# Early inversions spread over their whole steps, and bf16 picks and moved ScalarE work in the expert half of an adaLN block

## The chip, the cores and the metric

The kernel runs on one core of a Trainium2 chip. The time is device microseconds of one execution, and less is better. TensorE is PE in the rows (PEld are its weight loads), VectorE is DVE, ScalarE is ACT, GpSimd is POOL, and SyncE (SP) issues the DMAs.

## The reference

One transformer block with adaptive layer norms, 4 sequences of 1024 rows, 128 wide. Its attention solves a triangular system instead of multiplying by the probabilities; its feed-forward half adds a dense gated part and a layer of 2048 tiny experts that are picked by product keys.

```python
probs = softmax(q k^T * scale + causal_mask)          # 16 heads of 8
L = eye(s) - tril(probs, -1)
A = solve_triangular(L, diagonal(probs)[..., None] * v, lower=True)
x = x + ga * (A @ Wd.T + bd)
h = layernorm(x) * (1 + cb) + sb
sx, ix = top_k(sim[0], 8);  sy, iy = top_k(sim[1], 8)  # 4 heads, 128 keys a side
scores, pk = top_k(sx[:, None] + sy[None, :], 8)       # of the 64 sums
indices = take(ix * 128 + iy, pk)
w = silu(h . down_embed[indices]) * softmax(scores)
x = x + gb * (silu(h Wg.T) * (h Wu.T) @ Wd.T + sum(w * up_embed[indices]))
```

## The kernel before

Each engine has a program of its own, written out by hand, and the engines meet at counting semaphores. There is no scheduler: what stands behind a waiting instruction on an engine waits as well.

**Attention half.** A step is one block of 128 rows of two of the four sequences, so there are 16 steps, and block i has the steps 2i and 2i+1. PE makes score chunks, ScalarE their exponentials (`exponents`), GpSimd masks the diagonal ones and they go through DRAM into `xb`; `weighted_sums` adds what is known of the right side, and `sums_back` turns the sums, which ScalarE copies out (`r_evac`). `begin_inverse` (DVE) waits for that, inverts the denominators and signals GpSimd, whose `scaled` (L552) scales `xb`. `inverse` then inverts the 32 x 32 diagonal tiles in the buffer `zb`, 31 steps of one multiplication (L1274, into `tb`) and one addition (L1279), 62 instructions (NOPS). `turn_inverse` (L1287) transposes the result into `vt`. Seven pieces follow, called groups: PE's `multiply_inverse` (L915, the solve) and `add_known` (L925) in turn, with ScalarE's copies (`solved`) and DVE's `next_rows` (L1295, L1297) between them. GpSimd's `clear_inverse` resets `zb` for the next step once `turn_inverse` is done.

What stands where is set by a numbered list of slots. A slot holds at most one score chunk; the first six steps have EXTRA empty slots at their end. `jobs_at` spreads the units of the row maxima for the next step (PE L846 and L851, DVE L1231, all through one PSUM tile) over the slots of a step, `groups_at` says where the seven groups go, `begin_at` and `inv_at` where an inversion begins and how many of its operations a slot takes (the quota). In a slot DVE does maxima, then `next_rows`, then the operations of the inversion, between which further maxima may stand. Early steps are those for which `block_of(ss + 1) <= 2`, that is the inversions 0 to 4.

**Expert half.** Eight turns i, each of 128 rows of all four sequences. In a turn `one_hots` (DVE, L1408 to L1416) makes one-hot matrices in bf16, PE's `spread` (L1014) turns them into weights, `weigh` (DVE, L1427) multiplies them into the gated expert values `su`, and `expert_sum` (PE, L1025) adds them up. Between these stands the work for turn i+1: attention output (`attention_out`, PE L941 to L947, DVE from L1303), layer norm (`normed`, DVE; `turn_normed`, PE L953), dense gates, queries, similarities, the best keys, `selection` (DVE) and the expert gates (PE L1000, 16 chunks through two halves of one PSUM tile, ScalarE's Silu L700 after each). `selection` finds the eight best sums and their places, then picks the key numbers by comparing places with 0 to 7 (`oh`, fp32), multiplying and reducing. ScalarE's `selection` does the exponential of the scores behind the 16 copies. A Silu and an Exp need different tables, which an ACT_TABLE_LOAD brings in.

## Time and profile before

| | |
|---|---|
| median of 3 runs | 2177.54 us (2174.32 to 2178.51) |
| the profiled execution | 2178.26 us |
| its span, first to last instruction | 2176.2 us |
| busy: DVE, PE, ACT, POOL | 1641.2, 1554.8, 546.9, 163.8 us |
| mean granted clock of PE | 0.691 of 2.4 GHz |

The profile is one execution. Starts are microseconds from the start of the span. "Idle before" is how long the engine did nothing ahead of an instruction, and the name behind the arrow is the instruction that ended the wait. A line number is that of the kernel before. The granted clock is 1.00 at 2.4 GHz and 0.50 at 1.2 GHz.

### The profile page before, as it was taken

The page shows a single profiled execution, that of the slowest core. Times are in us where ns is not written, and L with a number is a line of the kernel's source. Part 1 is how long each engine was busy: PE and PEld are TensorE (multiplying, and loading weights), DVE is VectorE, ACT ScalarE, POOL GpSimd, SP SyncE. Part 2 cuts the span into 40 slices and gives each one's busy share as a digit, 9 for nine tenths or more (in the row PEclk, how much of TensorE's full clock was granted, in tenths as well). Part 3 has the DMA queues.
Part 4 walks back from the last instruction along what each step waited for, and adds up shares of the span by engine and source line. Part 5 has one row for each costly group of instructions (what it writes and reads, how often), then busy time and mean ns, then how long its engine had stood idle before and what let it go on. Part 6 is the DMA issues. An engine that isn't in the chain of part 4 may idle for free.

```text
span 2176.2 us, 49870 instructions
## 1 busy us (share of the span) xinstructions
PE 1554.8 (71%) x21856; PEld 1057.2 (49%) x21856; DVE 1641.2 (75%) x3738; ACT 546.9 (25%) x787; POOL 163.8 (8%) x137
## 2 busy tenths in 40 slices
PE   5852566667867777778778788577696876869676
PEld 4432344334535445445445356346464554646456
DVE  5963777887686786776776854688888989888886
ACT  2001122221322332323333444121212212122220
POOL 1001111110011001100110101000000000000000
PEclk9765555655555655655655766678797978879787
DMA  4587222230220220120202203100000000000000
GB/s 142 116 171 131 57 57 57 57 57 9 58 49 29 38 55 24 38 50 9 50 28 31 48 4 99 30 1 1 6 6 1 6 1 6 2 6 6 1 6 6
DMA packets 130498, 84.30 MB, mean 39 GB/s; under 512 B 100711, under 2 KB 118249, under 8 KB 125801
## 3 DMA queue, kind: packets, MB, share of 16 engines
q1 hardware_dynamic: 130280, 81.11, 16.8%
q8 instruction: 172, 2.82, 0.6%
q14 instruction: 46, 0.37, 0.1%
HBM read 31.54 MB, written 49.28 MB: 37 GB/s over the span
## 4 chain that ended last, share of the span: by engine, by line
DVE 45%; PE 32%; issue 12%; SPq 4%; POOL 2%; DMA 2%; ACT 1%; ACTq 0%; DVEq 0%; POOLq 0%
DVE mraw L1231 10%; DVE zb L1279 7%; DVE tb L1274 7%; PE pb L1000 5%; PE pb L1025 4%; PE pb L1014 3%; DVE r L1416 3%; PE pb L895 3%; PE pb L846 2%; PE pb L915 2%; DVE iv L1343 2%; DVE hoty L1412 2%; PE pb L925 2%; POOL cst L552 2%; PE pb L992 2%
## 5 line engine op out<-in xcount | busy, mean ns | idle before, releaser
L1231 DVE TENSOR_REDUCE mraw<-pb 128x2 f32<-128x1024 f32 (+3 forms) x304 | 354.4, 1166 | 155.7 <-PE pb L851 111.8
L846 PE MATMUL pb<-kall,qa 48*128 48x512 bf16 (+3 forms) x768 | 164.3, 466 | 231.0 <-DVE mraw L1231 198.1
L631 ACT ACTIVATE et<-pb 128x1024 f32<-128x1024 f32 x224 | 228.3, 1023 | 309.5 <-PE pb L862 308.0
L1274 DVE TENSOR_TENSOR tb<-cst,zb 128x31 f32<-128x31 f32 (+15 forms) x496 | 195.3, 394 | 73.9 <-POOL cst L552 61.3
L1279 DVE TENSOR_TENSOR zb<-zb,tb 128x31 f32<-128x31 f32 (+15 forms) x496 | 195.7, 395 | 13.5
L895 PE MATMUL pb<-et,a_all 128*9 128x128 f32 x3584 | 201.8, 364 | 2.5 <-ACT et L631 1.9
L846 PEld LDWEIGHTS pb<-kall,qa 48*128 48x128 bf16 x768 | 37.9, 109 | 293.1 <-DVE mraw L1231 249.1
L1014 PE MATMUL pb<-r,hoty 128*128 128x64 bf16 x3072 | 123.2, 207 | 65.9 <-DVE r L1416 54.0
L862 PE MATMUL pb<-qm,kall 50*128 50x128 bf16 x2304 | 157.3, 279 | 0.7 <-ACT ed L631 0.7
L1014 PEld LDWEIGHTS pb<-r,hoty 128*128 128x128 bf16 x3072 | 117.9, 107 | 76.8 <-DVE r L1416 56.9
L1025 PE MATMUL pb<-up_s,su 128*128 128x128 f32 x1024 | 134.0, 288 | 0.0
L1427 DVE TENSOR_TENSOR su<-su,pb 128x512 f32<-128x512 f32 x128 | 87.2, 681 | 56.2 <-PE pb L1014 55.3
L700 ACT ACTIVATE su<-pb 128x512 f32<-128x512 f32 x128 | 76.4, 597 | 210.9 <-PE pb L1000 210.9
L862 PEld LDWEIGHTS pb<-qm,kall 50*128 50x128 bf16 x2304 | 97.9, 119 | 60.2 <-issue 51.2
L1025 PEld LDWEIGHTS pb<-up_s,su 128*128 128x128 f32 x1024 | 125.8, 201 | 0.0
L895 PEld LDWEIGHTS pb<-et,a_all 128*9 128x9 f32 x3584 | 93.7, 108 | 63.8 <-issue 33.0
L1000 PE MATMUL pb<-h2T,down_s 128*128 128x512 f32 x256 | 120.0, 626 | 6.4 <-ACT su L700 6.4
L1416 DVE TENSOR_TENSOR r<-hotx,w 128x2048 bf16<-128x2048 bf16 x96 | 113.6, 1218 | 0.0
L545 POOL TENSOR_SCALAR_AFFINE_SELECT ed<-ed 128x2048 f32<-128x2048 f32 x32 | 67.8, 2121 | 593.9 <-ACT ed L631 593.9
L915 PE MATMUL pb<-rr,vt 32*32 32x8 f32 x3072 | 88.5, 195 | 22.0 <-DVE rr L1297 21.6
L631 ACT ACTIVATE ed<-pb 128x1024 f32<-128x1024 f32 x64 | 64.9, 1023 | 152.7 <-PE pb L862 152.5
L915 PEld LDWEIGHTS pb<-rr,vt 32*32 32x32 f32 x3072 | 84.4, 149 | 37.0 <-issue 36.8
(187 smaller groups left out, 2259.1 us busy)
## 6 DMA issues: line engine op xcount, KB each, us to landing
ed_d<-ed SPq DMA_DIRECT2D x32, 1024.0 KB, 4.5
cst<-ed_d SPq DMA_DIRECT2D x128, 64.0 KB, 5.1
qs_d<-qkp SPq DMA_DIRECT2D x48, 128.0 KB, 2.4
ks_d<-qkp SPq DMA_DIRECT2D x48, 128.0 KB, 2.4
qa<-qs_d SPq DMA_DIRECT2D x64, 96.0 KB, 2.6
kall<-ks_d SPq DMA_DIRECT2D x8, 672.0 KB, 22.4
xin<-L_attn_hidden_states SPq DMA_DIRECT2D x4, 512.0 KB, 8.0
out<-xs SPq DMA_DIRECT2D x8, 256.0 KB, 2.2
```

Of the source, the lines that this page charges most:

```text
L631: nc.scalar.activation(dst, src, ACT.Exp, scale=SCALE).then_inc(s["exp_done"], 1)
L846: last = mm(place, qa[64 * hh:64 * hh + KR, par, bb, g0 + m, :], kall[64 * hh:64 * hh + KR, batch(s_, bb), g0 + m, c0:c0 + w], start=True, ...
L862: last = mm(to[:, k * P:(k + 1) * P], kall[64 * hh:64 * hh + KR + 2, batch(s_, bb), g2, j * P:(j + 1) * P], qm[64 * hh:64 * hh + KR + 2, p ...
L895: last = mm(rT[32 * q:32 * q + HD + 1, h // 4, :], lhs, rhs, start=(s_, bb, q) not in started, stop=True, skip_group_check=True)
L915: last = mm(px[tile_of(c, h % 2), bb, h, :], vt[rows, bb * H + h, :], right, start=True, stop=True, skip_group_check=True)
L1000: mm(pb[0][:, (c % 2) * 512:(c % 2) * 512 + 512], down_s[:, c, :], hx, start=True, stop=True).then_inc(s["su_ps"], 1)
L1014: last = mm(spread_w(q)[:, j].rearrange("p c g -> p (c g)"), hoty[:, n % 2, at, :], r4[:, part, n % 2, at, :, :].rearrange("p c g -> p (c ...
L1025: last = mm(acc(i)[:, t, :], su[:, c, t, :], up_s[:, c, :], start=False, stop=True, skip_group_check=True)
L1231: V.reduce_max(mraw[:, bb, :, g0:g0 + count, c0 // 512], pb[0][:, :].rearrange("p (e n) -> p e n", e=2)[:, :, 0:count * w].rearrange("p e ...
L1274: V.tensor_tensor(tb[:, 0:u, 0:w], xb[:, par, j:j + 1, u:].broadcast_to([P, u, w]), zb[:, 0:u, j:j + 1].broadcast_to([P, u, w]), ALU.mult) ...
L1279: V.tensor_tensor(zb[:, 0:u, u:], zb[:, 0:u, u:], tb[:, 0:u, 0:w], ALU.add).then_inc(s["dve"], 1)
L1416: V.tensor_tensor(r4[:, part, m % 2, :, :, :], hotx[:, :, :, :], w4[:, part, mine, :].unsqueeze(2).broadcast_to(shape), ALU.mult).then_inc ...
```

## The change

In the attention half, for the inversions 0 to 4: `zb` becomes two buffers, used by turns, so that `clear_inverse` waits for the inversion before the last one. `begin_inverse` of a step moves to the end of the slot in which the sums are known, and the operations of the inversion start one slot later and are spread up to the slot in which the next step's sums are known, with a smaller quota. EXTRA grows from 8 to 10. The groups follow the end of the inversion as before, so that they now stand behind the next `begin_inverse` or just ahead of it. Later inversions keep their rule.

In the expert half: the picks work on bf16 tiles that are laid out with the eight candidates outermost (`picked`, `iotap`), and three additions take the place of the reduction. ScalarE writes the key numbers out to that shape (`indices_spread`, two copies, ahead of the expert gates). ScalarE's exponential moves from behind the 16 copies to between the fourth and the fifth. PE's `turn_normed` moves from ahead of the spread of the second sequence to behind its second quarter.

```diff
-zb = sb("zb", [P, NB, NB], at=att)
+zb = sb("zb", [P, 2, NB, NB], at=att)
...
-pabf = sb("pabf", [P, 2, B * RH * TOPK], at=ffn)
+pabf = sb("pabf", [P, 2, B * RH * TOPK], BF16, at=ffn)
+ivr = sb("ivr", [P, 2, TOPK, B * RH * TOPK], BF16, at=ffn)
+picked = sb("picked", [P, TOPK, B * RH * TOPK], BF16, at=ffn)
+iotap = sb("iotap", [P, TOPK, B * RH * TOPK], BF16, at=ffn)
...
-EXTRA = 8
+EXTRA = 10
...
-begin_at, inv_at, groups_at = {}, {}, [[] for _ in range(LAST + 1)]
+begin_at, begin_behind, inv_at, groups_at = {}, {}, {}, [[] for _ in range(LAST + 1)]
+def known_at(ss):
+    return next(g_ for g_ in range(LAST) if (ss, 1) in back_at[g_]) + 1
 at = 0
 for ss in range(STEPS - 1):
-    at = max(at, next(g_ for g_ in range(LAST) if (ss, 1) in back_at[g_]) + 1)
-    begin_at[at] = ss
-    if block_of(ss + 1) <= 2:
-        room = first[ss + 1] + len(chunks_of(ss + 1)) - at
-        quota = -(-NOPS // room)
+    early = block_of(ss + 1) <= 2
+    if early:
+        begin_behind[known_at(ss)] = ss
+        at = max(at, known_at(ss) + 1)
+        quota = -(-NOPS // (known_at(ss + 1) + 1 - at))
     else:
+        at = max(at, known_at(ss))
+        begin_at[at] = ss
         quota = 3 if block_of(ss + 1) > 3 else 4
     left = NOPS
-    if ss + 2 == STEPS:
-        latest = LAST
-    elif block_of(ss + 1) <= 2:
-        latest = first[ss + 2] - 1
-    else:
-        latest = slot(ss + 2, 0, 2 * block_of(ss + 2))
+    latest = LAST if ss + 2 == STEPS else slot(ss + 2, 0, 2 * block_of(ss + 2))
...
     def clear_inverse(ss):
-        if ss:
-            g.wait_ge(s["z_ready"], ss)
-        lk(nc.gpsimd.memset(zb[:, :, :], 0.0))
-        nc.gpsimd.memset(zb[:, :, :].rearrange("p k i -> p (k i)")[:, 0:NB * NB:NB + 1], 1.0).then_inc(s["zb_ready"], 1)
+        if ss >= 2:
+            g.wait_ge(s["z_ready"], ss - 1)
+        lk(nc.gpsimd.memset(zb[:, ss % 2, :, :], 0.0))
+        nc.gpsimd.memset(zb[:, ss % 2, :, :].rearrange("p k i -> p (k i)")[:, 0:NB * NB:NB + 1], 1.0).then_inc(s["zb_ready"], 1)
...
-    def selection(i):
+    def indices_spread(i):
+        a.wait_ge(s["ivf_ready"], i + 1)
+        for q in range(2):
+            nc.scalar.activation(ivr[:, q, :, :].rearrange("p a (m k) -> p a m k", k=TOPK),
+                                 ivf[:, q].rearrange("p m a -> p a m").unsqueeze(3).broadcast_to([P, TOPK, B * RH, TOPK]), ACT.Copy).then_inc(s["ivr_ready"], 1)
+    def exponentials(i):
-    def expert_gates(i):
+    def expert_gates(i, cs=range(NCH)):
-        for c in range(NCH):
+        for c in cs:
...
             queries(i + 1)
-            expert_gates(i + 1)
-            selection(i + 1)
+            indices_spread(i + 1)
+            expert_gates(i + 1, range(4))
+            exponentials(i + 1)
+            expert_gates(i + 1, range(4, NCH))
...
+    def normed_and_sum(i, more):
+        if more:
+            turn_normed(i + 1)
+            yield
+        yield from expert_sum(i, 0)
...
         run(spread(i, 0))
-        if more:
-            turn_normed(i + 1)
-        between(spread(i, 1), expert_sum(i, 0))
+        between(spread(i, 1), normed_and_sum(i, more))
             gates(i + 1)
...
-                            zb[:, 0:u, j:j + 1].broadcast_to([P, u, w]), ALU.mult).then_inc(s["dve"], 1)
+                            zb[:, par, 0:u, j:j + 1].broadcast_to([P, u, w]), ALU.mult).then_inc(s["dve"], 1)
-            V.tensor_tensor(zb[:, 0:u, u:], zb[:, 0:u, u:], tb[:, 0:u, 0:w], ALU.add).then_inc(s["dve"], 1)
+            V.tensor_tensor(zb[:, par, 0:u, u:], zb[:, par, 0:u, u:], tb[:, 0:u, 0:w], ALU.add).then_inc(s["dve"], 1)
...
-        V.transpose(vt[:, :, :].rearrange("p m i -> p i m"), zb[:, :, :].rearrange("p k i -> p i k")).then_inc(s["z_ready"], 1)
+        V.transpose(vt[:, :, :].rearrange("p m i -> p i m"), zb[:, ss % 2, :, :].rearrange("p k i -> p i k")).then_inc(s["z_ready"], 1)
...
         lk(V.tensor_tensor(allsc, svx, svy, ALU.add))
-        lk(V.tensor_copy(ivf[:, :, :, :].rearrange("p q t k -> p (q t k)"), iv[:, :, :, :, :].rearrange("p q t h k -> p (q t h k)")))
+        if i:
+            v.wait_ge(s["ivr_ready"], 2 * i)
+        V.tensor_copy(ivf[:, :, :, :].rearrange("p q t k -> p (q t k)"), iv[:, :, :, :, :].rearrange("p q t h k -> p (q t h k)")).then_inc(s["ivf_ready"], 1)
...
         for q in range(2):
-            lk(V.tensor_tensor(oh, pabf[:, q, :].unsqueeze(2).broadcast_to([P, TH * TOPK, TOPK]),
-                               cst[:, C_IOTA:C_IOTA + TOPK].unsqueeze(1).broadcast_to([P, TH * TOPK, TOPK]), ALU.is_equal))
-            o4 = oh.rearrange("p (m k) a -> p m k a", k=TOPK)
-            lk(V.tensor_tensor(o4, o4, ivf[:, q].unsqueeze(2).broadcast_to([P, TH, TOPK, TOPK]), ALU.mult))
-            lk(V.reduce_sum(sel[:, q, :], oh, AX.X))
+            lk(V.tensor_tensor(picked[:, :, :], pabf[:, q:q + 1, :].broadcast_to([P, TOPK, TH * TOPK]), iotap[:, :, :], ALU.is_equal))
+            v.wait_ge(s["ivr_ready"], 2 * i + q + 1)
+            lk(V.tensor_tensor(picked[:, :, :], picked[:, :, :], ivr[:, q, :, :], ALU.mult))
+            lk(V.tensor_tensor(picked[:, 0:4, :], picked[:, 0:4, :], picked[:, 4:8, :], ALU.add))
+            lk(V.tensor_tensor(picked[:, 0:2, :], picked[:, 0:2, :], picked[:, 2:4, :], ALU.add))
+            lk(V.tensor_tensor(sel[:, q, :], picked[:, 0, :], picked[:, 1, :], ALU.add))
             yield
...
     for k in prologue:
         max_job(k, nothing)
-    work = nothing
+    work = {ss: inverse(ss) for ss in range(STEPS - 1)}
-        if g_ in begin_at:
-            work = inverse(begin_at[g_])
...
             if g_ in inv_at:
                 ss, count = inv_at[g_]
                 for _ in range(count):
-                    next(work)
+                    next(work[ss])
-                if inv_at.get(g_ + 1, (None, 0))[0] != ss:
-                    turn_inverse(ss)
+            if g_ in begin_behind:
+                begin_inverse(begin_behind[g_])
+            if g_ in inv_at and inv_at.get(g_ + 1, (None, 0))[0] != inv_at[g_][0]:
+                turn_inverse(inv_at[g_][0])
...
+    lk(V.tensor_copy(iotap[:, :, :], cst[:, C_IOTA:C_IOTA + TOPK].unsqueeze(2).broadcast_to([P, TOPK, B * RH * TOPK])))
     run(selection(0))
```

The order of the instructions shows it at three places. First DVE round the second early inversion, from its last operations to the first of the third. Before:

```order
L1274 TENSOR_TENSOR tb<-cst,zb 128x31
L1279 TENSOR_TENSOR zb<-zb,tb 128x31
L1287 STREAM_TRANSPOSE vt<-zb 128x32x32
L1231 TENSOR_REDUCE mraw<-pb 128x2x2
L1295 TENSOR_TENSOR rr<-pb,rdn 32x16x8 x2
L1297 TENSOR_TENSOR rr<-rr,rn 32x256
L1231 TENSOR_REDUCE mraw<-pb 128x2x2
L1295 TENSOR_TENSOR rr<-pb,rdn 32x16x8 x2
L1297 TENSOR_TENSOR rr<-rr,rn 32x256
L1260 RECIPROCAL rdn<-rsb 128x32
L1262 STREAM_TRANSPOSE rdb<-rdn 128x32
L1274 TENSOR_TENSOR tb<-cst,zb 128x31
```

The same place of DVE with the change:

```order
L1291 TENSOR_TENSOR tb<-cst,zb 128x31
L1296 TENSOR_TENSOR zb<-zb,tb 128x31
L1304 STREAM_TRANSPOSE vt<-zb 128x32x32
L1248 TENSOR_REDUCE mraw<-pb 128x2x2
L1312 TENSOR_TENSOR rr<-pb,rdn 32x16x8 x2
L1314 TENSOR_TENSOR rr<-rr,rn 32x256
L1277 RECIPROCAL rdn<-rsb 128x32
L1279 STREAM_TRANSPOSE rdb<-rdn 128x32
L1248 TENSOR_REDUCE mraw<-pb 128x2x2
L1291 TENSOR_TENSOR tb<-cst,zb 128x31
```

With the change (line numbers are 17 higher here), one `next_rows` (the two `rr` rows) stands ahead of `begin_inverse` (RECIPROCAL and the transposition into `rdb`) where two stood, and one maximum follows it ahead of the first multiplication.

Then PE in the first turn of the expert half, from the spread of the first two sequences to the dense gates, before:

```order
L1014 MATMUL pb<-r,hoty 128x64 x96
L953 MATMUL pb<-cst,h 128x128 x4
L1014 MATMUL pb<-r,hoty 128x64 x48
L1025 MATMUL pb<-up_s,su 128x128 x8
L1014 MATMUL pb<-r,hoty 128x64 x48
L1025 MATMUL pb<-up_s,su 128x128 x8
L962 MATMUL pb<-h2T,wT 128x512
```

The same place of PE with the change:

```order
L1026 MATMUL pb<-r,hoty 128x64 x144
L965 MATMUL pb<-cst,h 128x128 x4
L1026 MATMUL pb<-r,hoty 128x64 x48
L1037 MATMUL pb<-up_s,su 128x128 x16
L974 MATMUL pb<-h2T,wT 128x512
```

The 4 matmuls of `turn_normed` (`pb<-cst,h`) stood behind 96 spread matmuls, all of the first sequence, and stand behind 144, half of the second sequence's included; the two halves of `expert_sum` (`up_s,su`) are now together.

Last ScalarE in the same turn, from the dense gates to the attention copy, before:

```order
L683 ACT_TABLE_LOAD
L683 ACTIVATE sgt<-pb 128x512 x4
L688 ACTIVATE qT<-pb 128x512 x4
L700 ACTIVATE su<-pb 128x512 x16
L692 ACT_TABLE_LOAD
L692 ACTIVATE wex<-wsub 128x128
L668 ACTIVATE sgt<-a_all 128x512
```

The same place of ScalarE with the change:

```order
L686 ACT_TABLE_LOAD
L686 ACTIVATE sgt<-pb 128x512 x4
L691 ACTIVATE qT<-pb 128x512 x4
L696 ACTIVATE ivr<-ivf 128x1024 x2
L709 ACTIVATE su<-pb 128x512 x4
L701 ACT_TABLE_LOAD
L701 ACTIVATE wex<-wsub 128x128
L709 ACT_TABLE_LOAD
L709 ACTIVATE su<-pb 128x512 x12
L671 ACTIVATE sgt<-a_all 128x512
```

The two `ivr` copies are new and stand ahead of the 16 `su` copies; the exponential stands behind four of these and has a table load on each side, where it had one ahead of it.

## Rows read from the trace of the kernel before

**Rows 1.** Part 4 of the page: the chain that ended last, shares by engine.
```profile
DVE 45%; PE 32%; issue 12%; SPq 4%; POOL 2%; DMA 2%; ACT 1%; ACTq 0%; DVEq 0%; POOLq 0%
```

**Rows 2.** Windows, five gaps: us; busy PE, PEld, DVE, ACT, POOL; clock; DMA.
```profile
241.10:259.60 18.50, 16.60 (x400) 13.59 (x400) 7.02 (x15) 2.73 (x9) 3.53 (x4) 0.59 0.45 31
302.40:321.40 19.00, 16.64 (x399) 13.93 (x401) 5.05 (x12) 2.84 (x9) 3.56 (x4) 0.55 0.01 3
364.40:382.60 18.20, 15.90 (x396) 12.80 (x384) 6.51 (x14) 2.84 (x9) 3.54 (x4) 0.59 0.01 3
428.80:446.50 17.70, 16.93 (x478) 13.72 (x474) 7.40 (x14) 4.88 (x11) 3.61 (x4) 0.64 0.02 4
491.90:514.00 22.10, 21.34 (x480) 15.99 (x479) 8.68 (x13) 4.88 (x11) 3.53 (x4) 0.50 0.01 2
```

**Rows 3.** Timeline of the second gap: start, us, engine, line, operation [idle before, releaser].
```profile
307.17 1.88 PE L925 MATMUL pb<-a_all,ed 32*32 32x8 f32 x64
...
312.11 1.92 PE L872 MATMUL pb<-cst,rts 128*128 128x36 f32 x8
...
318.06 0.35 DVE L1260 RECIPROCAL rdn<-rsb 128x32 f32<-128x32 f32 x1
...
318.94 2.34 POOL L552 TENSOR_TENSOR cst<-cst,rdb 128x1024 f32<-128x1024 f32 x1 [15.28 <-DVEq L1264]
...
321.38 0.54 DVE L1274 TENSOR_TENSOR tb<-cst,zb 128x31 f32<-128x31 f32 x1 [2.61 <-POOL cst L552]
```

**Rows 4.** Windows: one turn of the expert half, columns as in rows 2.
```profile
1909.50:2005.00 95.50, 72.97 (x701) 53.54 (x700) 81.69 (x231) 20.38 (x32) 0.00 (x0) 0.84 0.01 4
```

**Rows 5.** Timeline, same turn: the normed rows' transposition, PE and DVE.
```profile
1950.72 2.08 PE L953 MATMUL pb<-cst,h 128*128 128x128 f32 x8 [8.62 <-DVE h L1323]
...
1954.11 0.69 DVE L1427 TENSOR_TENSOR su<-su,pb 128x512 f32<-128x512 f32 x1 [3.45 <-PE pb L1014]
...
1965.08 0.69 DVE L1328 TENSOR_TENSOR cst<-sgt,pb 128x512 f32<-128x512 f32 x1 [1.02 <-ACT sgt L683]
```

**Rows 6.** Timeline, same turn: DVE through the selection and one-hots.
```profile
1910.64 0.29 DVE L1362 TENSOR_TENSOR wsub<-scs 128x128 f32<-128x128 f32 x1
...
1913.02 1.23 DVE L1369 TENSOR_TENSOR grid<-pabf,cst 128x1024 f32<-128x1024 f32 x1
...
1923.97 0.28 DVE L1380 TENSOR_REDUCE wsum<-wex 128x16 f32<-128x128 f32 x1 [2.59 <-ACT wex L692]
...
1928.91 1.23 DVE L1408 TENSOR_TENSOR hotx<-ix,iotac 128x2048 bf16<-128x2048 bf16 x1 [0.21 <-DVE w L1397]
...
1930.17 2.29 DVE L1412 TENSOR_TENSOR hoty<-iy,iotab 128x4096 bf16<-128x4096 bf16 x1
```

**Rows 7.** Timeline, same turn: PE's expert gates and ScalarE's end of them.
```profile
1906.97 14.64 PE L1000 MATMUL pb<-h2T,down_s 128*128 128x512 f32 x32
...
1908.10 0.60 ACT L700 ACTIVATE su<-pb 128x512 f32<-128x512 f32 x1 [25.00 <-PE pb L1000]
...
1922.26 1.28 ACT L692 ACT_TABLE_LOAD   x1
...
1923.56 0.31 ACT L692 ACTIVATE wex<-wsub 128x128 f32<-128x128 f32 x1
...
1924.44 1.16 PE L941 MATMUL pb<-cst,sgt 128*128 128x128 f32 x8 [2.83 <-ACT sgt L668]
```

**Rows 8.** Timeline, same turn: the end of attention_out on PE, DVE's next step.
```profile
1930.47 0.50 PE L947 MATMUL pb<-bdp,onesb 1*128 1x128 bf16 x3
...
1935.79 0.68 DVE L1303 TENSOR_TENSOR sgt<-pb,mod 128x512 f32<-128x512 f32 x1
```

**Rows 9.** Windows round two idle stretches of PE, columns as in rows 2.
```profile
1894.00:1895.00 1.00, 0.00 (x0) 0.00 (x0) 1.00 (x9) 0.00 (x0) 0.00 (x0) 0.90 0.00 0
...
1896.00:1901.00 5.00, 5.00 (x30) 4.78 (x31) 4.97 (x31) 0.00 (x0) 0.00 (x0) 0.50 0.01 2
...
1921.60:1924.40 2.80, 0.01 (x1) 0.00 (x0) 0.39 (x2) 2.71 (x4) 0.00 (x0) 1.00 0.00 0
```

More of the change, by code:

```diff
@@ L116, in adaln_block @@
             "ac_ready", "at_ps", "at_sb", "y_ps", "h2_ready", "var2", "sd2", "h2T_ps", "h2T_sb", "gu_ps", "sg", "act",
-            "mlp_ps", "q_ps", "q_sb", "sim_ps", "sim_red", "sub_ready", "ex_ready",
+            "mlp_ps", "q_ps", "q_sb", "sim_ps", "sim_red", "sub_ready", "ex_ready", "ivf_ready", "ivr_ready",
             "hot_y", "r_ready", "w_ps", "g_ready", "su_ps", "su_sb", "acc_ps", "out_ready", "out_st",
@@ L241, in adaln_block @@
         allsc = grid[:, :].rearrange("p (m a c) -> p m a c", a=TOPK, c=TOPK)
-        oh = grid[:, :].rearrange("p (m a) -> p m a", a=TOPK)
         def block_of(s_):
@@ L721, in _ @@
             solved(STEPS - 1, 3)
-            selection(0)
+            indices_spread(0)
+            exponentials(0)
             expert_gates(0)
```

## The prediction

> **What bounds the kernel now.** First the chain of waits: VectorE (DVE) holds 45% of it and TensorE (PE) 32% [rows 1], so the question in each stage is which of the two the other waits for. The program has an attention half (to about 1434 us) and an expert half of eight turns, and the change touches the start of the one and all of the other.
>
> In the attention half I looked at DVE between the end of one inversion (its last instruction is the transposition into vt, which ends where each window of [rows 2] begins) and the first multiplication of the next. There are five such gaps in the steps that the change re-plans, one a step. Their lengths add up to 95.5 us, and DVE is busy for 34.7 of them, so 60.8 us are idle, while PE is busy for 87.4 [rows 2]. So these gaps are PE's: the solve of the step just inverted, its add_known pieces (1.88 us each) and the sums of the next step stand in one queue, and begin_inverse waits for the last of the sums. After it GpSimd scales xb, 2.34 us, with DVE standing still for 2.61 [rows 3].
>
> In the expert half I read one turn: 95.5 us, DVE busy 81.7, PE 73.0 [rows 4]. DVE's idle time sits in a few places. Two matter here: 3.45 us behind the normed rows, where the first weighing waits for spread matmuls that stand behind turn_normed in PE's queue [rows 5], and 2.59 us in the selection, where DVE waits for ScalarE's exponential, which stands behind all 16 expert gates and a table load [rows 6, 7].
>
> **The change, part by part.**
>
> *Early inversions.* No DVE work goes away; the 62 operations of an inversion are put where the gaps were. What is left of a gap, taking the end of the vt transposition as T: in the second gap PE does the first solve (1.88) and the sums' way back (1.92) [rows 3], ScalarE's copy follows, and add_known (1.88) ends about T+5.8; DVE's next_rows then ends near T+6.9, begin_inverse near T+7.6, GpSimd's 2.34 and the hand-overs bring the first multiplication to about T+10.5, against 19.0 before. DVE has about 4 us of its own work in that time (two maxima, next_rows, begin_inverse), so some 6.4 us stay idle where 13.9 were: 7.5 gained. The first and fourth gaps have the way back ahead of the solve; there I get T+6.5, about 2 and 4 us idle for 11.5 and 10.3. In the fifth, begin_inverse follows the transposition at once: T+3.6, 3 idle for 13.4. The third is like the second but its turn job stands behind PE's sums, and I keep 7 idle for 11.7. That is 9.5 + 7.5 + 4.7 + 6.3 + 10.4 = 38 us. Not all stays. The solves are moved behind begin_inverse, onto slots that also hold a maximum unit, where PE needs about 1.9 + 1.0 us a slot and DVE's three or four operations and the maximum some 2.3 to 3. In the third, fourth and fifth periods the turn job now waits for PE's sums, some 3 us each, and slots with three operations instead of four cover less of a unit's round trip, about 1.5 us a period. I take 14 us off: **24 us**. Bounds: 61 if all idle time went, and 8 if PE is the limit throughout and only the GpSimd wait and some maxima are covered.
>
> The second zb buffer lets GpSimd clear it long before; that costs nothing, as GpSimd then stands idle. The twelve added slots hold no scores and cost no instruction. The xb loads for a step still start at its mask and, in the gap that is tightest (the first), would arrive about as the first multiplication can start; that is a microsecond, inside the 14.
>
> *Selection.* Before: six passes over 1024 fp32 elements, 1.23 us and a gap of 0.03 each [rows 6], 7.55 us. After, for each of two q: two bf16 passes over 1024, adds over 512 and 256, and one over 128 that writes fp32. No row has these. The nearest: 2048 bf16 elements take 1.23, 4096 take 2.29 [rows 6], so 0.52 us for 1024 more and 0.17 fixed: 0.69, 0.69, 0.43, 0.30 and at most 0.29 for the last. With gaps 2.55 for a q, 5.1 for both, 2.45 saved. If the new access patterns ran at the fp32 price they would cost about 0.5 more than before; I take the bf16 row, since the same engine and operations stand in it. The exponential comes earlier by far, so the 2.59 go as well: DVE could be 5.0 us earlier at the end of the selection.
>
> PE does not follow that far. ScalarE now does the exponential between its fourth and fifth gate copies: the first starts at 1908.10 and the fourth ends near 1911.4 [rows 7], the scores are ready at 1910.93 [rows 6], then a load of 1.28, 0.31 for the exponential, 1.28 back [rows 7], 2.9 us. PE's gates need 14.64 us for 16 chunks, 0.92 each, the copies 0.60 [rows 7], and PE runs at most two chunks ahead, so its seventh waits 2.5 us and the last copy ends at 1924.6 instead of 1922.25. The attention copy behind it starts 0.85 later than before (it used to stand behind the exponential), and PE's attention_out ends at 1931.8 instead of 1930.97. DVE's next step on it was at 1935.79 [rows 8]. By its own work DVE would reach it at 1930.8; it must wait to 1931.85. So 3.95 us of the 5.0 are gained, and PE sets it.
>
> The Trainium skill's page "ScalarE: Activation LUTs", section "What ACT_TABLE_LOAD costs", gives about 2.66 us for a switch of table set, 1.28 of it the load and the rest a drain, and says to batch by set, which this change gives up. The trace shows the 1.28 and no drain: the exponential starts 0.02 us after the load's end [rows 7]. By the page's figure the hold would be 5.6 us, attention_out 2.7 later, and the turn's gain 1.2.
>
> PE's granted clock can take some of it. After about 2 us of idleness in front of 1895 it stood at the lower level, 1.2 GHz, and five busy microseconds were done at it; another idle stretch, of 2.8 us, was still granted 2.4 GHz to its end [rows 9]. The 2.5 us stall lies between. A fall costs half of about five microseconds, 2.5; on the other side attention_out now starts after a shorter pause and may keep the higher level. I take 3.7 us a turn, bounds 1.3 and 5.0. Seven turns have a selection for the next: **26 us**. ScalarE's two index copies, 1024 elements each, cost at most 1.2 us each by the gate copies' 0.60 for 512; they fall in the 25.00 us in which ScalarE stood idle ahead of its first gate copy [rows 7]. Their input, the cast indices, is ready ahead of the 32 searches that DVE makes before the scores. I count them as hidden; what ran into the first gate copy would push PE's gates back by as much. The iotap table is one copy on DVE's path to the first selection: 0.7 us lost, once.
>
> *The normed transposition* (PE's turn_normed). It moves behind the first two quarters of the second spread. Those need only the one-hots, ready when DVE starts on the normed rows, so PE does them in the 2.8 us at the end of the 8.62 in which it stood idle [rows 5]. DVE's 3.45 us go: they are PE's 2.08 for the transposition and one quarter, 1.37. But from there PE sets the pace up to the gates, for which DVE already waits about a microsecond apiece [rows 5]. Two quarters, some 2.7 us, leave its queue, so the gates come about 2.5 us earlier, and DVE waits the other 0.9 at the first of them. Gain 2.5 a turn, bounds 0 and 3.45, seven turns: **17.5 us**.
>
> Sum: 24 + 26 + 17.5 - 0.7 = 67 us. The profiled execution took 2178.3 us (span 2176.2 and 2.1 around it), the median is 0.8 lower: **2111 us**.
>
> **The rivals.** *The early half gives little:* PE's near-full gaps [rows 2] mean that it only moves the wait from DVE's begin to its maxima. Then 8 instead of 24: 2127. For it: PE is 92% busy there; against: PE's queue holds two or three solves ahead of the sums in each gap, which the new order puts behind them. *The early half gives more:* PE's solves hide well, 40 us: 2095. *ScalarE's detour costs more:* a longer hold at the table loads or a fall of the clock in every turn leaves 1.3 us a turn: 2128. The skill's table rule above would come out here; by the row it is the less likely. *The picks do not get cheaper* (the change does not do what it says): DVE is 2.1 us earlier instead of 5.0, and 7 x 1.6 = 11 us are missing: 2122. *Slower:* the stall puts PE at 1.2 GHz and it stays there through the gates, because ScalarE's hold keeps it waiting. Sixteen chunks at 1.83 us end 14.6 us later, DVE's attention step comes 8.3 us later instead of 3.95 earlier, less 2.5: 5.8 us lost a turn, 41 in seven, against 24 gained: 2195. It decides from about 11 of 16 chunks at the lower level; against it stands that the clock came back after five busy microseconds [rows 9].
>
> **How the numbers follow.** Forecast (2100 to 2122) 0.55; little in the early half 0.15; ScalarE's detour 0.10, both of these (2144) 0.03; more in the early half 0.10; picks 0.03; slower 0.04. The range 2091 to 2136 takes in all but the last of these and the pair. Differences under 0.2% could not be told from no change. Faster 0.95, same 0.01, slower 0.04.
>
> **What would show it.** In the early half: transposition to first multiplication near 4 to 11 us instead of 18 to 22; DVE about 85% busy between 205 us and the fifth begin_inverse, which should come some 25 us earlier. If DVE then waits for maxima of PE, the little rival is right. In the expert half: picks of about 0.69 us; no DVE wait at wsum; a DVE wait of about one microsecond at the attention step; a PE pause of 2.5 us after the sixth chunk, and its clock behind it; no wait at the weighing behind the normed rows; turns of about 89 us.

## The result and the profile after

The changed kernel takes 2096.70 us (median of 4 runs, 2095.09 to 2099.86); the kernel before took 2175.93 us beside it (4 runs, 2172.43 to 2178.51). The ratio is 0.9643, 95% interval 0.9618 to 0.9667. The profiled execution is 2099.86 us with a span of 2098.1, 78.1 us shorter than before.

Where the 78 us came from is read off four marks on VectorE: the first begin_inverse, the first one-hots of the expert half, those of the last turn, and the end.

| from, to | before, us | after, us | less |
|---|---|---|---|
| start to the first begin_inverse | 179.9 | 176.5 | 3.4 |
| to the first one-hots | 1271.1 | 1241.1 | 30.0 |
| to the last one-hots (seven turns) | 669.0 | 626.3 | 42.7 |
| to the end of the span | 56.2 | 54.1 | 2.0 |

The differences are taken ahead of rounding. The first row is no gain by itself: the first multiplication behind that begin_inverse starts at 205.1 us for 205.2. Counted from this multiplication, the first one-hots come after 1212.5 us instead of 1245.8, so the early half is worth 33.3 us.

The chain that ended last, by engine (the page's part 4, which answers to [rows 1]): TensorE and VectorE hold less of it, and issue, DMA and SyncE's queue more.

```profile
DVE 35%; PE 28%; issue 19%; DMA 6%; SPq 6%; ACT 3%; POOL 3%; DVEq 0%; POOLq 0%
```

**The early half.** The first five rows are the five gaps of [rows 2] in the kernel after, from the end of the transposition into vt to the first multiplication of the next inversion; the last is the stretch from there to the seventh begin_inverse. Columns as in rows 2.

```profile
241.98:248.12 6.14, 5.86 (x144) 4.56 (x144) 3.85 (x9) 0.55 (x2) 3.17 (x3) 0.50 0.24 14
291.99:302.12 10.13, 9.06 (x229) 8.26 (x231) 3.84 (x7) 1.40 (x5) 2.43 (x2) 0.50 0.01 3
346.37:357.27 10.90, 10.26 (x233) 8.49 (x235) 4.29 (x8) 1.40 (x5) 2.43 (x2) 0.50 0.01 2
407.36:413.16 5.80, 5.28 (x136) 4.11 (x136) 2.35 (x7) 0.56 (x2) 4.24 (x4) 0.50 0.02 6
466.49:469.65 3.16, 3.02 (x80) 2.40 (x82) 0.40 (x2) 0.56 (x2) 2.44 (x2) 0.50 0.02 5
469.65:565.45 95.80, 76.41 (x1394) 48.76 (x1391) 66.42 (x122) 25.54 (x39) 6.90 (x7) 0.52 0.15 38
```

The same last stretch of the kernel before:

```profile
514.02:599.34 85.32, 63.02 (x1076) 38.26 (x1074) 61.99 (x114) 24.32 (x35) 7.02 (x7) 0.56 0.20 42
```

The gaps are 36.1 us long instead of 95.5, and VectorE (third busy time) is idle for 21.4 us of them instead of 61: 39.6 us less. The last row shows what is given back: it is 10.5 us longer than before, as the solves of the fifth inversion now stand in it (TensorE busy 76.4 for 63.0 us), and VectorE is idle in it for 29.4 us instead of 23.3.

**The expert half.** One turn as a window, for [rows 4]: 88.8 us for 95.5, at a mean clock of 0.88 for 0.84.

```profile
1846.90:1935.70 88.80, 72.48 (x703) 52.09 (x702) 79.20 (x235) 23.37 (x35) 0.00 (x0) 0.88 0.02 4
```

These are VectorE's waits in six turns, from the second one-hots to the last, in the view of the waits: the engine, tile and line that waited, whom for, us in total, times, the longest. Before (569.9 us, VectorE busy for 490.4):

```profile
DVE su L1427 <- PE pb L1014: 39.4, 12, 3.5
DVE cst L1328 <- ACT sgt L683: 18.4, 18, 1.5
DVE wsum L1380 <- ACT wex L692: 11.9, 5, 2.6
```

After (532.7 us, busy for 475.0):

```profile
DVE cst L1345 <- ACT sgt L686: 21.1, 24, 1.0
DVE su L1447 <- PE pb L1026: 18.7, 6, 3.1
DVE sgt L1320 <- PE pb L959: 7.3, 6, 1.3
```

The balance closes: 15.4 us of work, 20.7 us of waiting for spread weights (su) and 11.9 for the exponential (wsum) are gone; 2.7 us at the dense gates (cst) and 7.3 at the attention step (sgt) are new. That is 38.0 less, and the six turns are 37.3 shorter.

The work is the picks. One q, VectorE, times of the kernel after (start, us):

```profile
1855.45 0.69 DVE L1388 TENSOR_TENSOR picked<-pabf,iotap 128x1024 bf16<-128x1024 bf16 x1
1856.18 0.69 DVE L1390 TENSOR_TENSOR picked<-picked,ivr 128x1024 bf16<-128x1024 bf16 x1
1856.90 0.43 DVE L1391 TENSOR_TENSOR picked<-picked 128x512 bf16<-128x512 bf16 x1
1857.36 0.29 DVE L1392 TENSOR_TENSOR picked<-picked 128x256 bf16<-128x256 bf16 x1
1857.69 0.29 DVE L1393 TENSOR_TENSOR sel<-picked 128x128 f32<-128x128 bf16 x1
```

They take the place of the 1.23 us passes of [rows 6]. ScalarE and TensorE in the same turn, from the timeline:

```profile
1847.79 2.00 ACT L696 ACTIVATE ivr<-ivf 128x1024 bf16<-128x1024 f32 x2 [22.16 <-DVE ivf L1372]
...
1852.97 1.28 ACT L701 ACT_TABLE_LOAD   x1
1854.26 0.31 ACT L701 ACTIVATE wex<-wsub 128x128 f32<-128x128 f32 x1
1854.59 1.28 ACT L709 ACT_TABLE_LOAD   x1
...
1846.88 1.88 PE L1012 MATMUL pb<-h2T,down_s 128*128 128x512 f32 x4
1850.33 3.80 PE L1012 MATMUL pb<-h2T,down_s 128*128 128x512 f32 x8 [1.57 <-ACT su L709]
1856.53 5.90 PE L1012 MATMUL pb<-h2T,down_s 128*128 128x512 f32 x9 [2.40 <-ACT su L709]
...
1874.61 0.69 DVE L1320 TENSOR_TENSOR sgt<-pb,mod 128x512 f32<-128x512 f32 x1 [1.29 <-PE pb L959]
```

TensorE pauses twice in the expert gates: 1.57 us, because the two index copies run into the first gate copy, and 2.40 us for the exponential between its two table loads. The granted clock (the number behind the five busy times) round these places, in windows of the kernel after; the first is the similarities and the dense half at the turn's end, then the second pause, the gates behind it, attention_out, and the normed transposition:

```profile
1838.00:1846.00 8.00, 7.46 (x73) 7.34 (x74) 7.93 (x51) 0.00 (x0) 0.00 (x0) 1.00 0.01 2
1854.00:1857.00 3.00, 0.59 (x2) 0.30 (x2) 2.83 (x7) 2.93 (x5) 0.00 (x0) 1.00 0.30 90
1858.00:1861.00 3.00, 3.00 (x5) 1.07 (x4) 2.78 (x7) 0.89 (x2) 0.00 (x0) 0.51 0.00 0
1872.00:1877.00 5.00, 5.00 (x60) 3.96 (x58) 3.61 (x9) 0.00 (x0) 0.00 (x0) 0.50 0.02 3
1886.00:1893.00 7.00, 6.14 (x105) 5.97 (x105) 6.86 (x12) 1.31 (x2) 0.00 (x0) 0.59 0.01 2
```

Two things differ from before. The fall at the turn's end, where five microseconds were done at 1.2 GHz [rows 9], is gone, though the same pause of TensorE stands ahead of the last similarities; and there is a new one in the gates, behind the second pause. TensorE's last similarities and VectorE's sum of the best scores, before:

```profile
1896.00 2.08 PE L981 MATMUL pb<-wT,qT 64*128 64x128 f32 x16 [3.07 <-DVE iv L1343]
...
1903.66 1.23 DVE L1352 TENSOR_TENSOR grid<-sv 128x1024 f32<-128x1024 f32 x1
```

And after:

```profile
1838.54 1.16 PE L993 MATMUL pb<-wT,qT 64*128 64x128 f32 x16 [3.07 <-DVE iv L1360]
...
1846.20 1.23 DVE L1369 TENSOR_TENSOR grid<-sv 128x1024 f32<-128x1024 f32 x1
```

The gates begin 3.31 us behind that sum before (1906.97 in [rows 7]) and 0.68 us behind it now. Of the seven times that the kernel before does this, the gates begin 2.3 to 3.3 us behind the sum in six and 0.67 us in one; in that one VectorE doesn't wait for the exponential either, so that the wait at wsum hung on the clock too.

### The profile page after: what moved, and what is told of

It reads as the page before. It is cut to its first block, busy times and chain, and to the rows that moved or that the text cites. A ratio compares the mean times of both kernels' runs of the same rounds, so it can differ in the third digit from the quotient of the medians.

```text
span 2098.1 us, 49956 instructions
## 1 busy us (share of the span) xinstructions
PE 1551.9 (74%) x21856; PEld 1046.4 (50%) x21856; DVE 1617.7 (77%) x3771; ACT 569.6 (27%) x810; POOL 162.8 (8%) x137
## 4 chain that ended last, share of the span: by engine, by line
DVE 35%; PE 28%; issue 19%; DMA 6%; SPq 6%; ACT 3%; POOL 3%; DVEq 0%; POOLq 0%
DVE mraw L1248 5%; DVE zb L1296 5%; DVE tb L1291 5%; PE pb L1012 4%; DMA ed_d<-ed 3%; DVE iv L1360 3%; PE pb L1026 3%; PE pb L1037 3%; PE pb L927 2%; DVE sv L1353 2%; DMA cst<-ed_d 2%; PE pb L937 2%; DVE r L1436 2%; DVE su L1447 2%; POOL cst L555 1%
## 5 line engine op out<-in xcount | busy, mean ns | idle before, releaser
L1026 PE MATMUL pb<-r,hoty 128*128 128x64 bf16 x3072 | 131.0, 212 | 65.1 <-DVE r L1436 54.9
L1026 PEld LDWEIGHTS pb<-r,hoty 128*128 128x128 bf16 x3072 | 124.6, 111 | 76.8 <-DVE r L1436 57.3
L1012 PE MATMUL pb<-h2T,down_s 128*128 128x512 f32 x256 | 133.4, 675 | 34.2 <-ACT su L709 34.2
L1037 PE MATMUL pb<-up_s,su 128*128 128x128 f32 x1024 | 126.4, 279 | 0.0
L1037 PEld LDWEIGHTS pb<-up_s,su 128*128 128x128 f32 x1024 | 119.1, 193 | 0.0
L1447 DVE TENSOR_TENSOR su<-su,pb 128x512 f32<-128x512 f32 x128 | 87.0, 680 | 30.2 <-PE pb L1026 29.4
L662 ACT ACTIVATE a_all<-pb 32x128 f32<-32x128 f32 x128 | 35.5, 277 | 268.3 <-PE pb L927 266.7
L1012 PEld LDWEIGHTS pb<-h2T,down_s 128*128 128x128 f32 x256 | 46.0, 207 | 115.7 <-ACT su L709 99.9
```

Of the source, the lines that this page charges most:

```text
L1012: mm(pb[0][:, (c % 2) * 512:(c % 2) * 512 + 512], down_s[:, c, :], hx, start=True, stop=True).then_inc(s["su_ps"], 1)
L1026: last = mm(spread_w(q)[:, j].rearrange("p c g -> p (c g)"), hoty[:, n % 2, at, :], r4[:, part, n % 2, at, :, :].rearrange("p c g -> p (c ...
L1037: last = mm(acc(i)[:, t, :], su[:, c, t, :], up_s[:, c, :], start=False, stop=True, skip_group_check=True)
```

## The experiments

All times are medians of four runs, each kernel beside runs of the kernel before on the same chip (medians 2172.59 for the first four kernels, 2171.92 for the next four, 2177.78 for the last four). Theory 1 is that the parts cost what the rows say and add up; its rival is that the places where TensorE's clock falls decide part of it.

**The two halves apart.** The first has the attention half of the diff alone (zb, EXTRA, the plan, the order of VectorE's slots), the second the rest alone.

> The early half of the change alone; the expert half is that of the kernel before. Theory 1, the parts add: the first one-hots of the expert half start 33 us earlier than before (1451.0 became 1417.6 with the whole change), the turns stay at 95.5 us, the time falls by 33 us, to about 2143. Rival, the sum of the prediction: the early half is worth 24 us and the other 9 come from elsewhere (the first selection, the clock at the end): 2152.

Measured: 2139.43 us, ratio 0.9826 (0.9777 to 0.9875). Turns of 93.0 to 95.9 us from the second on, as before; from the first begin_inverse to the first one-hots 1239.4 us, 31.7 less.

> The expert half of the change alone; the attention half is that of the kernel before. Theory 1, the parts add: first one-hots at about 1450, turns of 88.8 us from the second on, 43 to 45 us less, about 2132. Rival: part of the gain of a turn hangs on where TensorE's clock falls, and that on when the turns begin; then the turns are not the 88.8 us that they are with the whole change but up to 2 us longer, and the time is up to 14 us higher, 2146.

Measured: 2133.28 us, ratio 0.9813 (0.9769 to 0.9856). Seven turns 626.0 us, from the second on 88.6 to 89.0, the same as with the whole change. So the two halves add up within the noise (33 and 39 us, 72 of 79 by the medians, each give or take some 10 us), and by the traces each gives alone what it gives in the whole change (31.7 for 30.0 us and 43.0 for 42.7); neither needs the other.

**The normed transposition back.**

```diff
 run(spread(i, 0))
-between(spread(i, 1), normed_and_sum(i, more))
+if more:
+    turn_normed(i + 1)
+between(spread(i, 1), expert_sum(i, 0))
```

> The whole change, with turn_normed back ahead of the second spread. Theory 1: from attention_out's first step on VectorE to the next sum of the best scores a turn took 63.4 us before and 60.4 after; all 3.0 us of it are the moved transposition. Seven turns then give back 21 us: 2118, with a wait of about 3.4 us at the first weighing behind the normed rows. The prediction's term was 2.5 a turn: 2114. Rival: the wait behind the normed rows is back, but the gates of the dense part, for which VectorE waited four times about a microsecond, take it up, so that under 1 us a turn is lost: about 2103.

Measured: 2124.07 us, ratio 0.9763 (0.9719 to 0.9808), 27 us slower than with the whole change, more than either theory gave. VectorE's waits in the six turns:

```profile
DVE su L1442 <- PE pb L1026: 39.3, 12, 3.4
DVE cst L1340 <- ACT sgt L686: 18.4, 18, 1.6
DVE sgt L1315 <- PE pb L959: 9.9, 5, 2.7
```

The wait at the weighing is back (18.7 to 39.3), the gates give back 2.7, and the wait at the attention step grows by 2.6, which neither theory had. The turns are no longer alike (90.7 to 93.2 us) and the last stretch is 2.2 us longer.

**The exponential back behind the copies.**

```diff
-expert_gates(i + 1, range(4))
-exponentials(i + 1)
-expert_gates(i + 1, range(4, NCH))
+expert_gates(i + 1)
+exponentials(i + 1)
```

> The whole change, with ScalarE's exponential back behind the 16 copies. Theory 1: TensorE's pause of 2.40 us in the expert gates goes and so does the fall of its clock there (1.8 us), the copies end about 1863.8 in the turn that was read, the exponential 1.6 us later, and VectorE, at 1861.4 for the sum of the exponentials, waits 4 us for it, 12 us of work ahead of the attention step, which is then 2.7 us later than the 1874.6 of now: 2.7 us a turn, 19 in seven, 2116. Rival: the early exponential gives as much as it takes (TensorE's pause and clock), so that its place doesn't matter: 2097.

Measured: 2122.87 us, ratio 0.9764 (0.9721 to 0.9808), 26 us slower. In the six turns VectorE waits:

```profile
DVE wsum L1399 <- ACT wex L701: 28.1, 6, 5.5
```

28.1 us for the exponential: 4.16 in every other turn, close to theory 1's 4.0, and 5.1 or 5.5 in those between, in which the clock falls at the turn's end and the gates begin 3.3 us behind the sum of the best scores instead of 0.67. The 7.3 at the attention step are gone. The rival, that the place of the exponential doesn't matter, falls.

**The fp32 picks back.** The picks of [rows 6] as before, no index copies, the exponential still between the copies.

> The whole change without the bf16 picks: fp32 picks as before, no index copies on ScalarE, the exponential still between the fourth and the fifth gate copy. Theory 1, time is what the rows add up to: VectorE's picks take 2.45 us more, TensorE's pause of 1.57 us ahead of its third gate chunk goes, so attention_out is ready when VectorE comes to it, and of the 1.29 us that VectorE waits there now the rest pays for the picks: 1.2 us a turn, 8 in seven, about 2105. Theory 2, the places where TensorE's clock falls decide: the kernels with one part undone had turns 3.4 us longer where rows say 2.7 to 3.0, and the last stretch 2.1 longer; then here too some 2 us come on top, 2110 to 2118.

Measured: 2103.35 us, ratio 0.9676 (0.9624 to 0.9728), 6.7 us slower; turns of 89.7 to 90.3 us, 1.3 longer. That is theory 1 within 2 us: VectorE is busy 15.7 us longer in the six turns and doesn't wait at the attention step at all. The picks save 2.45 us a turn, and half of it goes into that wait. That the index copies make the wait, by TensorE's pause, is not shown here: the pause of 1.57 us is gone, but the clock falls at the turn's end again, and from the second turn on the gates begin 2.3 to 3.4 us behind the sum of the best scores, for 0.68, and in most of these turns end no earlier.

**The cast earlier.**

```diff
+if i: v.wait_ge(s["ivr_ready"], 2 * i)
+V.tensor_copy(ivf..., iv...).then_inc(s["ivf_ready"], 1)
 lk(V.tensor_tensor(allsc, svx, svy, ALU.add))
-if i: v.wait_ge(s["ivr_ready"], 2 * i)
-V.tensor_copy(ivf..., iv...).then_inc(s["ivf_ready"], 1)
```

> The whole change, with the cast of the indices ahead of the sum of the best scores on VectorE instead of behind it (1.26 us earlier), so that ScalarE's two index copies end 1.26 us earlier. Theory 1: TensorE's pause of 1.57 us ahead of its third gate chunk shrinks to 0.3, attention_out ends 1.2 us earlier, VectorE's wait of 1.29 us for it goes but for 0.1: 1.2 us a turn, 8 in seven, 2088. Theory 2: the shorter turn moves the falls of the clock to other places, and TensorE gives back what it won: 2097 or more.

Measured: 2094.60 us (2087.04 to 2097.62), ratio 0.9631 (0.9575 to 0.9687): not to be told from the whole change. The turns show why: two are 87.2 us, 1.6 less where theory 1 has 1.2, and four are 87.9, 88.5, 88.9 and 90.0. In the 90.0 VectorE waits 2.68 us at the attention step, in the 87.2 not at all. Each theory holds in some of the turns.

**TensorE's sums later.** On top of the early cast:

```diff
 def normed_and_sum(i, more):
...
-    yield from expert_sum(i, 0)
...
 gates(i + 1)
-between(spread(i, 2), expert_sum(i, 1))
+between(spread(i, 2), expert_sum(i, 0))
...
-between(spread(i, 3), expert_sum(i, 2))
+between(spread(i, 3), expert_sum(i, 1))
+if more: next(alike)
+run(expert_sum(i, 2))
 if more: run(alike)
```

> As the one with the early cast, and TensorE's sums of the experts of the first three sequences stand one stretch later each: the first behind the dense gates, the second behind the queries, the third between the last two similarities. TensorE is now busy without a pause from the normed rows to the queries while VectorE waits four times about a microsecond for the gates and 3.11 us at a weighing. Theory 1: 3.8 us leave TensorE's queue ahead of the gates and of that weighing and fill its idle 3.07 us at the last similarities: 4 us a turn off, 28 in seven, about 2060. Rival: VectorE is the bound with 79.2 us busy of 88.8 and TensorE's clock falls in the new pauses: under 1.5 us a turn, 2078 to 2088.

Measured: 2096.03 us, ratio 0.9647 (0.9595 to 0.9699), no gain. Its first two dense gates come with no wait, but the third doesn't (timelines of VectorE and TensorE):

```profile
1718.18 0.69 DVE L1347 TENSOR_TENSOR cst<-sgt,pb 128x512 f32<-128x512 f32 x1 [3.79 <-ACT sgt L686]
...
1713.85 1.95 PE L974 MATMUL pb<-h2T,wT 128*128 128x512 f32 x2 [2.30 <-DVE cst L1347]
```

The third gate's matmuls wait for VectorE's product of the first, whose PSUM tile they take over, and VectorE comes to that only after its one-hots. What the spared waits gave, the third took, and more (27.3 us at the gates in six turns for 21.1). Neither of my theories had this. The rival's fall of the clock in a new pause is there (two matmuls take 1.95 us here for 1.02 elsewhere), but the time is above its range too.

**The quota of before.**

```diff
-quota = -(-NOPS // (known_at(ss + 1) + 1 - at))
+quota = -(-NOPS // (first[ss + 1] + len(chunks_of(ss + 1)) - at))
```

> The whole change, but the early inversions take as many operations a slot as by the rule of before (6, 5, 5, 4, 4 instead of 5, 4, 4, 3, 3), so that they end some slots ahead of the next sums. Theory 1, the spread is what gains: the solves come ahead of the sums in TensorE's queue again, VectorE stands idle behind the inversion, and of the 30 us that the early half is worth most goes: sixth begin_inverse 20 to 30 us later, about 2115 to 2125. Rival: it is the place of begin_inverse at the slot's end and the added slots that gain, 2097.

Measured: 2126.19 us, ratio 0.9786 (0.9734 to 0.9839), 29 us slower; the sixth begin_inverse comes 320.6 us after the first (330.8 before, 289.9 with the whole change). The gaps are back, the first and the fourth for instance:

```profile
237.24:253.05 15.81, 14.09 (x296) 12.44 (x296) 7.00 (x15) 2.17 (x7) 3.84 (x4) 0.50 0.51 44
...
413.11:437.81 24.70, 22.99 (x556) 18.11 (x556) 10.22 (x22) 5.44 (x13) 2.44 (x2) 0.56 0.01 3
```

From the first multiplication to the first one-hots it takes 1242.2 us for 1212.5: 29.7 of the 33.3 us are lost. The spread is what gains, not the place of begin_inverse nor the added slots by themselves.

**TensorE's pauses filled.** This tests the clock by itself: busy(n) is n matmuls into a PSUM tile that nothing reads then; they add no work that the reference asks for. The first kernel has them on top of the early cast, the second on top of the whole change.

```diff
+def busy(count):
+    for _ in range(count):
+        mm(pb[1][:, 0:512], down_s[:, 0, :], up_s[:, 0:4, :]..., start=True, stop=True)
 def attention_out(i):
+    if i >= 2: busy(1)
...
 for c in range(NCH):                                # expert_gates
+    if i and c == 6: busy(2)
...
 n = B * i + t                                       # spread
+if i and t == 1: busy(5)
```

> As the one with the early cast, and TensorE does matmuls whose result nothing reads (0.92 us each at full clock) in three pauses of a turn: two ahead of the seventh gate chunk, one ahead of attention_out, five ahead of the second spread. Theory 1, the turn's length hangs on the clock's falls behind these pauses: the granted clock stays at 1.00 from the gates to the dense gates, VectorE's wait at the attention step (0 to 2.68 us a turn with the early cast) goes, and all turns are 87 us or less: about 2081. Rival: the clock falls all the same, or the added matmuls push the real ones back: 2094 or more.

Measured: 2088.76 us (2084.57 to 2092.78), ratio 0.9606 (0.9570 to 0.9641), between theory 1 (2081) and the rival (2094).

> The whole change with the same added matmuls in the same three pauses. Theory 1: the 4.2 us that attention_out takes at 1.2 GHz become 2.4 or so, VectorE's wait of 1.29 us for it and that of 0.4 at the first dense gate go: 1.7 us a turn, 12 in seven, about 2085. Rival: the clock falls all the same, or the added matmuls push the real ones back: 2097 or more.

Measured: 2089.61 us (2084.84 to 2091.61), ratio 0.9605 (0.9571 to 0.9640). In both all six turns are 87.2 us (one 87.4), with the early cast and without it. The six turns of the second, as one window, and VectorE's waits in it:

```profile
1510.20:2033.54 523.34, 458.41 (x4295) 318.31 (x4294) 474.62 (x1404) 140.91 (x211) 0.00 (x0) 0.93 0.02 4
```

```profile
DVE cst L1355 <- ACT sgt L686: 19.6, 24, 1.0
DVE su L1457 <- PE pb L1036: 18.7, 6, 3.1
```

The same window of the kernel after:

```profile
1511.26:2043.91 532.65, 433.57 (x4202) 311.38 (x4202) 475.03 (x1404) 140.19 (x210) 0.00 (x0) 0.89 0.02 4
```

TensorE is busy for 25 us more and the six turns are 9.3 us shorter: the 7.3 of waiting at the attention step are gone, and 1.5 at the gates. The clock didn't stay at 1.00, as theory 1 had it (0.93 in the mean, 0.89 without the filling): it still fell twice a turn instead of three times, for shorter and where VectorE doesn't wait. Both kernels' slowest runs (2092.78 and 2091.61) are below the fastest of the whole change (2095.09), and below the fastest of the first kernel under the next heading (2094.95), which ran beside them and is as fast as the whole change.

The first microsecond behind TensorE's pause at the turn's end, in two turns of the second kernel that follow each other; the pause is 3.07 us in both:

```profile
1656.75:1657.75 1.00, 1.00 (x16) 0.97 (x16) 1.00 (x6) 0.00 (x0) 0.00 (x0) 1.00 0.00 0
1743.94:1744.94 1.00, 1.00 (x8) 1.00 (x10) 1.00 (x6) 0.00 (x0) 0.00 (x0) 0.50 0.00 0
```

Whether the fall comes at once or a little later, from the second turn on the gates begin 2.1 to 3.5 us behind the sum of the best scores, as in the kernel before, and it costs these turns nothing. The 1.57 us pause isn't there in them, as the index copies are done when the third gate chunk comes. In the first turn the gates begin 0.68 us behind the sum and have the pause, and they end as late as those of the second turn: 19.6 us behind the sum.

**One buffer, and eight empty slots.**

```diff
-zb = sb("zb", [P, 2, NB, NB], at=att)     # the first
+zb = sb("zb", [P, NB, NB], at=att)
...
-        EXTRA = 10                        # the second
+        EXTRA = 8
```

> The whole change with one zb buffer, cleared by GpSimd once turn_inverse is done. Theory 1, the second buffer is worth nothing by itself: the next inversion starts 3.2 to 10.9 us behind the transposition, and GpSimd's two clears take 0.95 and 0.16 us; the fifth gap alone, 3.16 us, grows by under half a microsecond: 2097. Rival: the clears stand ahead of the scaling of xb in GpSimd's queue and each early gap grows by their 1.1 us, some 6 us in all: 2103.

Measured: 2096.93 us, ratio 0.9649 (0.9615 to 0.9682), the same; the early gaps are 6.06, 9.90, 10.40, 5.88 and 3.61 us.

> The whole change with 8 empty slots at the end of an early step, as before, instead of 10; a slot then takes 6, 6, 5, 4, 4 operations or so. Theory 1: empty slots hold no work, the spread by slots is only coarser, and the sixth begin_inverse moves by less than 4 us: 2094 to 2101. Rival: the seven groups of a solve stand in fewer, fuller slots and TensorE and VectorE wait for each other in them, about 2 us a period: 2107.

Measured: 2105.28 us, ratio 0.9689 (0.9655 to 0.9723), 8.6 us slower. The profiled run is the fastest of the four (2100.76); from the first multiplication to the first one-hots it takes 1219.4 us for 1212.5. The third and the fourth gap with eight slots:

```profile
345.47:346.20 0.73, 0.59 (x23) 0.62 (x25) 0.73 (x1) 0.00 (x0) 0.73 (x2) 0.50 0.00 0
396.75:413.80 17.05, 15.17 (x382) 12.26 (x384) 6.24 (x13) 2.55 (x8) 2.44 (x2) 0.53 0.01 3
```

The third gap, like the second (1.01), all but vanishes, and the fourth is long again, like the fifth (17.42), with VectorE waiting for the sums as before. By the plan's table (quotas of 6, 4, 4, 4 and 4) the second and third inversions end in the very slot of the next begin_inverse. The fourth has 19 slots ahead of that one, so that 62 operations are rounded up to 4 a slot and end four slots ahead of it; with ten empty slots it has 21, takes 3 a slot and ends one slot ahead. The rival's size is right, and its reason is the larger part: VectorE's idle time is 23.2 us for 21.4 in the five gaps together, but 24.9 for 17.0 within the five inversions, where in the second and third (13.3 for 5.3) it waits for TensorE's row maxima and pieces of the solve. Behind the last early step it is 25.3 us for 29.4.

## Why the prediction was right, and where not

It forecast 2111 with a range of 2091 to 2136; the time is 2096.7: inside the range, but below the likeliest case (2100 to 2122) and next to the rival of more in the early half (2095). The early half did give more, though not that rival's 40 us. In the terms of the sum:

- *Gaps of the early half.* Right: the first multiplications come at T+6.1, 10.1, 5.8 and 3.2 in the first, second, fourth and fifth gap for 6.5, 10.5, 6.5 and 3.6 forecast; the third, for which there was only an idle time of 7 us, has 6.6. 39.6 us of idle time are gone from them for 38.
- *The 14 us taken off.* This is the term that was too large. Idle time within the inversions grew only from 13.5 to 17.0 us in five periods, all but a little of it in the fifth (2.1 to 5.8); in the others the moved solves take the place of the ones of the step before. Behind the last early step idle time grew by 6.1 us. So 9.6 us came off, and from the first begin_inverse to the first one-hots 30.0 us were gained for 24. That this sum closes is in part chance: VectorE is also idle for 2.0 us more ahead of the first multiplication and 2.1 behind the seventh begin_inverse, and busy for 4.1 less. The steadier figure is the 33.3 us from the first multiplication on. The eight kernels above that share the whole attention half take 1210.6 to 1214.7 us from there, this one 1212.5, and the kernel with the expert half of the change alone 1245.7, like the kernel before (1245.8); counted from the first begin_inverse the eight differ by 9 us (1234.8 to 1244.1). The two signs named for it came: the fifth begin_inverse is 35.9 us earlier where about 25 was forecast, and VectorE is 87% busy up to it.
- *Second buffer, added slots.* The buffer costs and gives nothing, as said. That the twelve slots cost nothing was right and not enough: without them 8.6 us are lost.
- *Picks.* 5.1 us as forecast, to 0.01 us an instruction; so the bf16 row was the one to take.
- *The index copies.* Wrong: I counted them as hidden and looked only at ScalarE's idle 25.00 us. Its input came at the end of those, 0.1 us ahead of the first gate chunk's end, and TensorE paused 1.57 us. That hangs on the early start of the gates: in no turn of the kernels above in which they begin 2 us or more behind the sum of the best scores is there such a pause.
- *ScalarE's detour.* Right: a pause of 2.40 for 2.5, a wait of 1.29 us at the attention step for about one. The rival of a costlier switch falls: the exponential starts 0.01 us behind its load, and the next gate copy (1855.88) 0.01 behind the load back. That rival's other condition, a fall of the clock in every turn, did come, but not its price. The 2.66 us that the Trainium skill's page "ScalarE: Activation LUTs", section "What ACT_TABLE_LOAD costs", gives for a switch aren't in this trace, only its 1.28 for the load.
- *The clock.* Half right. It fell in the gates behind the pause, as the bounds allowed, and attention_out, which by the prediction might keep the higher level, ran at 1.2 GHz (0.50 from 1872 to 1877). What I had not seen is that it no longer falls at the turn's end, where before TensorE did its similarities and dense half at 1.2 GHz and reached the gates 2.6 us later than now, measured from VectorE's sum of the best scores (3.31 us then, 0.68 now). That paid for most of the index copies' pause and of the fall (1.57 and 1.9 us), so VectorE's way from that sum to the attention step became 3.7 us shorter (32.1 to 28.4), the figure forecast. That the term came out right with these missing is luck. In the one turn of the kernel before whose gates begin 0.67 us behind the sum, the way is 29.6 us: against that turn the change gains 1.2, so more than half of the 3.7 hangs on where the clock fell before.
- *Normed transposition.* 3.0 us a turn on VectorE's way from the attention step to the next sum of the best scores (63.4 to 60.4), for 2.5; the gates took 0.45 of it back for 0.9.
- *Turns.* 42.7 us in seven for 43.5. The first 3.4 and last 2.0 us of the table were not in the sum. The stretch from the last one-hots to the last instruction of TensorE or VectorE has 51.0 to 53.7 us in kernels whose work there is the same but for the added matmuls (51.5 in this one, 53.6 before): 53.4 to 53.7 where the granted clock is low about 40 us into it, 51.0 to 51.5 where it is not. The first begin_inverse comes at 173.9 to 178.1 us in the other kernels and the first multiplication behind it at 200.3 to 205.2. I can't say what of the last 2.0 us is the change's doing; the first 3.4 are lost again ahead of that multiplication.
- *Rivals.* Little in the early half, picks not cheaper, TensorE at 1.2 GHz through the gates: none occurred. Of 16 chunks two or three were done at the lower level; the last of these rivals needed about eleven.

The undone parts of the expert half sum to more than the whole (6.7 + 26 + 27 us against 39 to 45). By the filled kernels some of this is the clock: at equal work of VectorE, the wait at the attention step goes with the place of its falls, from 0 to 2.7 us a turn. And in each of these three kernels the fall at the turn's end is back, in all turns but the first or, with the exponential behind the copies, in every other one. How much of the excess that is was not taken apart. Why the pause of 3.07 us at the turn's end is followed by a fall or not stays open: its first microsecond is at 1.2 GHz five times of seven in the kernel before, never in this one, and three times of seven in the second filled kernel.

## What to carry to other kernels

Spreading a serial chain over the whole stretch up to the next thing it must wait for gains more than starting it early: what matters is that its end meets the producer's, and a quota that is rounded up per slot can miss that by several slots. Count such a gain from a mark that doesn't move by itself from kernel to kernel. When work is handed to an idle engine, look when its input arrives, not how long the engine idles. When a change removes a wait of VectorE, write the balance of all its waits over several turns: it tells within a microsecond what was gained and which engine has the rest.

## What the runs showed of the hardware that I had not expected

TensorE's granted clock made turns of equal work differ by 2.8 us (87.2 to 90.0 with the early cast). A few matmuls that nobody reads, put where TensorE would have paused, took 9.3 us off six turns. And the same pause of 3.07 us, in turns of one kernel that all last 87.2 to 87.4 us, was followed by 2.4 GHz in one turn and 1.2 in the next. The Trainium skill's page "TensorE: Matmul & The Clock Gate", section "HAM oscillation — how this bites in real kernels", warns of kernels whose clock falls again and again between bursts; here a fall followed pauses of 1.57 and 2.40 us with 3.8 us of work between them, and no run tells how short a pause must be to be safe.
